# Scores stage: turned rows of x loaded from memory and normalised along the free axis, in place of transposes on TensorE

### What does this kernel compute?

```python
# B, S, DIM, H, HD = 16, 256, 512, 4, 128; E = 8 experts, top 2, and a shared one
def layernorm(x, eps=1e-5):
    return (x - mean(x, -1)) / sqrt(var(x, -1) + eps)

def xattn(x, ctx):                      # x is the layernorm of the input
    Q, K, V = (einsum('bshd,hde->bshe', t, Wh) for t in (x, ctx, ctx))
    scores = einsum('bshe,bthe->bhst', Q, K) / sqrt(HD)
    A = maximum(abs((scores * Dn).sum(axis=0)), 1.0)      # summed over the batch
    O = einsum('hst,bthe->bshe', A, V)
    Y = layernorm(O, eps=1e-3) * gn_gamma + gn_beta
    W = relu(x @ wg_w)                  # the gate
    return (W * Y) @ wo_w

x = x + tanh(g_xattn) * xattn(layernorm(x), ctx)
x = x + tanh(g_ffn) * moe(layernorm(x))
```

### What does the change do?

The kernel is also given x with each tile already turned (x_t). For every batch but the first, the turned tile is loaded beside the rows. The rows serve only for mean and variance; these, with the scale, are stored to DRAM as 4 numbers a partition and loaded back as one row of 512 numbers in every partition (spread, 256 KB). VectorE subtracts the mean and multiplies by the scale on the turned tile, in place. The splits into high and low read this tile rather than PSUM. The first batch is still transposed, into the gate's banks. The gate has two banks. Moments run three batches ahead rather than two, the low part of x goes ahead of that of q, and the loads of decay, Wh and the first context rows move one step later.

```diff
         ident, at_hi, at_lo, gates = keep["ident"], keep["at_hi"], keep["at_lo"], keep["gates"]
         x_in = sb("x_in", [P, 2, 2, DIM], F32)
-        xn = sb("xn", [P, 2, 2, DIM], F32)
+        xt_in = sb("xt_in", [P, 2, 2, KC, P], F32)
+        spread = sb("spread", [P, 2, 4 * P], F32)
+        first_rows = xt_in[:, 0, :, :, :].rearrange("p q c t -> p q (c t)")
         low = Region(keep["ring"], 0, 2 * EXW)
         xt_hi, xt_lo = low.take([2, 2, KC, P]), low.take([2, 2, KC, P])
         ct_in = sb("ct_in", [P, 2, H, S], F32)
...
         stats = sb("stats", [P, 2, 2, 6], F32)
         mv = sb("mv", [P, 2, 2, 2], F32)
         sd = sb("sd", [P, 2, 2], F32)
-        rstd = sb("rstd", [P, 2, 2], F32)
         eps = sb("eps", [P, 1], F32)
         warm = sb("warm", [P, 1], F32)
         decay = sb("decay", [P, 3, DIM], F32)
...
         masked = wg_in
         s_ps = pb("s_ps", [P, 3, DIM])
-        t_ps = pb("t_ps", [P, 2, DIM])
         q_ps = pb("q_ps", [P, 2, DIM])
-        w_ps = pb("w_ps", [P, DIM])
+        w_ps = pb("w_ps", [P, 2, DIM])
         consts_in, wg_loaded, decay_loaded = sem("consts_in"), sem("wg_loaded"), sem("decay_loaded")
         x_loaded = [sem("x_loaded0"), sem("x_loaded1")]
         ct_loaded = [sem("ct_loaded0"), sem("ct_loaded1")]
+        xt_loaded = [sem("xt_in_loaded0"), sem("xt_in_loaded1")]
+        stat_stored = [sem("stat_stored0"), sem("stat_stored1")]
+        spread_loaded = [sem("spread_loaded0"), sem("spread_loaded1")]
+        rstd_ready = sem("rstd_ready")
         gate_store = keep["gate_store"]
         g_made, g_high, g_split = sem("g_made"), sem("g_high"), sem("g_split")
...
             sp.dma_start(ident[:, :], io["ident"]).then_inc(consts_in, 16)
             sp.dma_start(wg_in[:, :, :], io["wg"]).then_inc(wg_loaded, 16)
+            sp.dma_start(ct_in[:, 0, :, :], io["ct_batch"](0)).then_inc(ct_loaded[0], 16)
+            sp.dma_start(gates[:, 0:2], io["gates"]).then_inc(gates_loaded, 16)
+            sp.dma_start(x_in[:, 1, :, :], io["x_batch"](1)).then_inc(x_loaded[1], 16)
+
             def step(b, k):
-                if not (isinstance(b, int) and b == 0):
-                    wait(sp, xn_ready, b - 1)
-                    sp.dma_start(x_in[:, k, :, :], io["x_batch"](b)).then_inc(x_loaded[k], 16)
-                wait(sp, ct_low, b - 1)
-                sp.dma_start(ct_in[:, k, :, :], io["ct_batch"](b)).then_inc(ct_loaded[k], 16)
                 if isinstance(b, int) and b == 0:
-                    sp.dma_start(gates[:, 0:2], io["gates"]).then_inc(gates_loaded, 16)
-                if isinstance(b, int) and b == 1:
+                    return
+                wait(sp, xt_low, 2 * b - 2)
+                sp.dma_start(xt_in[:, k, :, :, :], io["x_turned"](b)).then_inc(xt_loaded[k], 16)
+                if is_between(b, 0, B - 1):
+                    if isinstance(b, int) and b == 1:
+                        sp.wait_ge(xn_ready, 1)
+                    wait(sp, var_ready, b)
+                    sp.dma_start(x_in[:, 1 - k, :, :], io["x_batch"](b + 1)).then_inc(x_loaded[1 - k], 16)
+                if not (isinstance(b, int) and b == 1):
+                    wait(sp, ct_low, b - 2)
+                    sp.dma_start(ct_in[:, 1 - k, :, :], io["ct_batch"](b - 1)).then_inc(ct_loaded[1 - k], 16)
+                wait(sp, rstd_ready, b)
+                sp.dma_start(io["stat_store"](b), mv[:, k, :, :].rearrange("p q m -> p (q m)")).then_inc(stat_stored[k], 16)
+                sp.wait_ge(stat_stored[k], (b + k) * 8)
+                wait(sp, xn_ready, b - 1)
+                sp.dma_start(spread[:, k, :], io["stat_spread"](b)).then_inc(spread_loaded[k], 16)
+                if isinstance(b, int) and b == 2:
                     sp.dma_start(decay[:, :, :], io["decay"]).then_inc(decay_loaded, 16)
                     sp.dma_start(keep["wh"][:, :, :], io["wh"]).then_inc(mix_loaded, 16)
...
                     sp.dma_start(keep["slots"][:, :, :], io["blank"]).then_inc(keep["mix_consts"], 16)
             pairs(sp, B, 4, step)
+            sp.wait_ge(ct_low, B - 2)
+            sp.dma_start(ct_in[:, (B - 1) % 2, :, :], io["ct_batch"](B - 1)).then_inc(ct_loaded[(B - 1) % 2], 16)
             sp.wait_ge(keep["c_low"], 1)
             sp.dma_start(keep["c_in"][:, 0, :, :], io["c_batch"](2)).then_inc(keep["c_loaded"][0], 16)
...
             def xt_high_part(b, k):
                 for q in range(2):
-                    act.wait_ge(xt_made, 2 * b + q + 1)
-
+                    if isinstance(b, int) and b == 0:
+                        act.wait_ge(xt_made, q + 1)
+                        source = bank(w_ps, q).rearrange("p (k t) -> p k t", k=KC)
+                    else:
+                        act.wait_ge(xn_ready, b + 1)
+                        source = xt_in[:, k, q, :, :]
                     wait(act, gate_made, 2 * b - 2)
-                    act.activation(xt_hi[:, k, q, :, :], bank(t_ps, q).rearrange("p (k t) -> p k t", k=KC),
-                                   ACT.Copy).then_inc(xt_high, 1)
+                    act.activation(xt_hi[:, k, q, :, :], source, ACT.Copy).then_inc(xt_high, 1)
             def ct_high_part(b, k):
...
             def gate_out(b, q):
                 act.wait_ge(gate_made, 2 * b + q + 1)
                 wait(act, gate_store[q], 16 * b)
-                act.activation(w_out[:, q, :], w_ps[:, :], ACT.Relu).then_inc(gate_relu, 1)
+                act.activation(w_out[:, q, :], w_ps[:, q, :], ACT.Relu).then_inc(gate_relu, 1)
                 act.wait_ge(gate_relu, 2 * b + q + 1)
                 act.dma_start(io["gate_tile"](b, q), w_out[:, q, :]).then_inc(gate_store[q], 16)
...
             act.wait_ge(wg_loaded, 16)
             act.activation(wg_hi[:, :, :], wg_in[:, :, :], ACT.Copy).then_inc(wg_high, 1)
             ct_high_part(0, 0)
+            root(2, 0)
             def step(b, k):
                 if isinstance(b, int) and b == B - 4:
...
                         high = keep[{"wh": "wh_hi", "c_in": "c_hi"}[n]]
                         flat = [t[:, :, :] if n == "wh" else t[:, :, :, :] for t in (high, keep[n])]
                         act.activation(flat[0], flat[1], ACT.Copy).then_inc(mix_high, 1)
+                if is_between(b, 0, B - 1):
+                    xt_high_part(b + 1, 1 - k)
                 for i in range(2):
                     act.wait_ge(q_made, 2 * b + i + 1)
                     wait(act, s_added, b)
                     act.activation(q_hi[:, 2 * i:2 * i + 2, :], bank(q_ps, i).rearrange("p (h s) -> p h s", h=2),
                                    ACT.Copy).then_inc(q_high, 1)
                 if is_between(b, 0, B - 1):
-                    xt_high_part(b + 1, 1 - k)
                     ct_high_part(b + 1, 1 - k)
-                if is_between(b, 0, B - 2):
-                    root(b + 2, k)
-                if isinstance(b, int) and b == B - 1:
-                    gate_out(B - 2, 1)
-                else:
+                if not (isinstance(b, int) and b == 0):
+                    gate_out(b - 1, 1)
+                if is_between(b, 0, B - 1):
                     gate_out(b, 0)
-                if not isinstance(b, int) or b < B - 2:
-                    gate_out(b, 1)
+                if is_between(b, 0, B - 3):
+                    root(b + 3, 1 - k)
             pairs(act, B, 4, step)
...
             def moments(b, k, n):
                 dve.wait_ge(x_loaded[k], (b - k) * 8 + 16)
+                wait(dve, stat_stored[k], (b - 2 + k) * 8)
                 for q in range(2):
                     ins = dve.bn_stats(stats[:, k, q, :], x_in[:, k, q, :])
                 ins.then_inc(chain, 1)
...
                     ins = dve.bn_aggr(mv[:, k, q, :], stats[:, k, q, :])
                 ins.then_inc(var_ready, 1)
+            def normalise_rows():
+                dve.wait_ge(sd_ready, 1)
+                dve.reciprocal(mv[:, 0, :, 1], sd[:, 0, :]).then_inc(chain, 1)
+                dve.wait_ge(chain, 2)
+                for q in range(2):
+                    ins = dve.tensor_scalar(first_rows[:, q, :], x_in[:, 0, q, :], mv[:, 0, q, 0:1],
+                                            mv[:, 0, q, 1:2], ALU.subtract, ALU.mult)
+                ins.then_inc(xn_ready, 1)
+
+            def root_inverse(b, k):
+
+                dve.wait_ge(sd_ready, b + 1)
+                dve.reciprocal(mv[:, k, :, 1], sd[:, k, :]).then_inc(rstd_ready, 1)
+
             def normalise(b, k, n):
-                dve.wait_ge(sd_ready, b + 1)
-                dve.reciprocal(rstd[:, k, :], sd[:, k, :]).then_inc(chain, 1)
-                dve.wait_ge(chain, n + 2)
-                wait(dve, xt_made, 2 * b - 2)
-                for q in range(2):
-                    ins = dve.tensor_scalar(xn[:, k, q, :], x_in[:, k, q, :], mv[:, k, q, 0:1],
-                                            rstd[:, k, q:q + 1], ALU.subtract, ALU.mult)
-                ins.then_inc(xn_ready, 1)
+
+                dve.wait_ge(spread_loaded[k], (b + k) * 8)
```

(54 more changed lines are left out.)

### What does the profiler show before the change?

One profiled execution on the slowest core, in us unless ns is written; L12 is line 12 of the kernel. 1 busy time (PEld: TensorE's weight loads), 2 busy tenths in 40 slices (PEclk: granted clock), 3 DMA queues, 4 the chain that ended last, 5 costly groups with the idle time before them and its releaser, 6 DMA issues.

```text
span 1089.4 us, 21089 instructions
## 1 busy us (share of the span) xinstructions
PE 1036.3 (95%) x6586; PEld 935.6 (86%) x6586; DVE 576.5 (53%) x1092; ACT 480.0 (44%) x922; POOL 577.0 (53%) x533
## 2 busy tenths in 40 slices
PE   6999999799999998898999999999999999999995
PEld 4899988798899997788999999898888888888884
DVE  7767765367777776476555555443333333333331
ACT  3343445454565554344444444334434434444442
POOL 7889883567666766107776000125455455455442
PEclk7999999899999999699999999999999999999998
DMA  9989983458667759835589998758888888875654
GB/s 357 383 302 302 312 294 125 167 203 289 243 236 270 250 209 383 302 121 186 184 267 298 329 326 310 252 169 195 211 209 211 218 202 197 215 170 101 105 97 59
DMA packets 102675, 252.21 MB, mean 232 GB/s; under 512 B 13088, under 2 KB 21920, under 8 KB 101824
## 3 DMA queue, kind: packets, MB, share of 16 engines
q1 hardware_dynamic: 65760, 160.97, 43.7%
q0 software_dynamic: 24864, 64.46, 25.1%
q10 hardware_dynamic: 11968, 25.69, 6.6%
HBM read 146.34 MB, written 104.73 MB: 230 GB/s over the span
## 4 chain that ended last, share of the span: by engine, by line
PE 52%; DVE 2%; issue 1%; ACT 1%; DMA 0%; POOL 0%; POOLq 0%; DVEq 0%; ACTq 0%
PE mm_ps L1558 17%; PE mm_ps L1497 13%; PE mm_ps L1573 10%; PE mm_ps L1509 7%; PE x_ps L1525 3%; PE h_ps L1532 2%; DMA out_dram<-pair,slots 0%; DVE h L1348 0%; ACT L1149 0%; DVE experts_f L1327 0%; DVE a_split L1358 0%; DVE ring L1375 0%; ACT a_split L1158 0%; ACT ring L1169 0%; POOL out_dram L1474 0%
## 5 line engine op out<-in xcount | busy, mean ns | idle before, releaser
L1558 PE MATMUL mm_ps<-ring,xt 128*128 x1136 | 195.1, 324 | 0.0
L1497 PEld LDWEIGHTS mm_ps<-xt,ring 128*128 128x128 f32 x1408 | 183.8, 193 | 10.1 <-issue 1.8
L1558 PEld LDWEIGHTS mm_ps<-ring,xt 128*128 128x128 f32 x1136 | 185.8, 188 | 7.4 <-issue 1.9
L1497 PE MATMUL mm_ps<-xt,ring 128*128 128x256 f32 x1408 | 186.2, 285 | 1.3 <-PEq L552 0.8
L1380 DVE SCALAR_TENSOR_TENSOR h<-silu,mm_ps 128x352 f32<-128x352 f32 x71 | 37.0, 521 | 231.1 <-ACT silu L1182 231.1
L929 PE MATMUL y_ps<-ring 128*128 128x512 f32 x384 | 120.9, 428 | 2.9 <-DVE ring L819 2.7
L1573 PE MATMUL mm_ps<-ring,ht_split 128*128 (+1 forms) x426 | 117.7, 411 | 3.8 <-issue 0.7
L1509 PE MATMUL mm_ps<-ring,a_split 128*128 128x512 f32 x352 | 98.5, 398 | 4.7 <-DVE a_split L1358 3.5
L1474 POOL DMA_INDIRECT out_dram<-pair,slots x36 | 57.3, 1592 | 85.5 <-ACT pair L1200 58.4
L1573 PEld LDWEIGHTS mm_ps<-ring,ht_split 128*128 128x128 f32 (+1 forms) x426 | 75.8, 188 | 30.4 <-issue 18.4
L1462 POOL DMA_INDIRECT pair<-xn_s,slots x36 | 35.9, 997 | 121.6 <-issue 105.8
(11 more groups left out here) (188 smaller groups left out, 1911.0 us busy)
## 6 DMA issues: line engine op xcount, KB each, us to landing
ring<-expert_s SPq DMA_DIRECT2D x36, 640.0 KB, 5.7
x_in<-x_dram SPq DMA_DIRECT2D x32, 512.0 KB, 5.6
xt_s<-xt_split SPq DMA_DIRECT2D x32, 512.0 KB, 2.9
xt<-xt_s SPq DMA_DIRECT2D x32, 512.0 KB, 6.1
ring<-shared_s SPq DMA_DIRECT2D x4, 2112.0 KB, 10.1
pair<-gu_dram SPq DMA_DIRECT2D x24, 352.0 KB, 4.6
ct_in<-ctx_t_dram SPq DMA_DIRECT2D x16, 512.0 KB, 6.4
c_in<-ctx_dram SPq DMA_DIRECT2D x16, 512.0 KB, 4.2
```

The lines of the kernel that those rows point to most:

```text
L1497: mm = pe.matmul(gu_shared(k, side), ring[:, at:at + P], xt[b % 2][:, :, p, c * P:(c + 1) * P], start=(c == 0 and p == 0), stop=(c == KC - ...
L1558: mm = pe.matmul(gu_routed(k, side), xt[k][:, 0, p, c * P:(c + 1) * P], ring[:, bass.ds(r * EXW + at, INT)], start=(c == 0 and p == 0), st ...
```

### What were the times without the change?

| what | value |
|---|---|
| runs | 1089.69, 1092.35, 1092.59 us; median 1092.35 |
| the profiled execution, span | 1091.25 us, 1089.4 us |
| PE busy | 1036.3 us (95%) |
| PEld busy | 935.6 us (86%) |
| DVE, ACT, POOL busy | 576.5, 480.0, 577.0 us |
| HBM read, written | 146.34, 104.73 MB |

### What did the forecast say?

VectorE, at 11.1 us a batch, was to replace TensorE as the limit while the splits last: 1092.4 + 7 - 4 + 4 for the start, about 1099, shaded to 1098 us, range 1082 to 1110.

### Did it help?

The kernel now needs 6.6% more time.

The changed kernel takes 1162.7 us (1158.9 to 1168.8, 4 runs) against 1091.3 us: a ratio of 1.066, interval 1.0603 to 1.0717, so 71 us slower.

The account below looks back on a forecast made before the run.

Parts of the forecast that it names:

- the length of a batch, 11.1 us: Scores stage: VectorE's batch summed as 7.9 + 1.4 + 0.5 low part + 0.8 its added wait + 0.5 dependencies.
- waits for GpSimd: VectorE operations with all operands in memory wait during GpSimd's weight splits; such work rises from about 2.2 to 4.9 us undisturbed.
- 0.5 for dependencies: Term of 0.5 us a batch for dependencies in VectorE's predicted 11.1 us a batch.
- 4 us for the start: Start: gate weights' low part stands behind third-batch moments, first normalisation behind store and spread load; 4 us added.
- TensorE's side: Scores stage: eight matmuls a batch go, 0.13 us each, so 1.0 us a batch and about 15 us in all.
- VectorE's operations: Two whole 1024-wide operations at 1.67 us each, 3.35 us, replace two 512-wide normalisations at 0.98 us each.
- VectorE's limit: VectorE replaces TensorE as limit while the splits last, some twelve batches: plus 0.6 us each, 7 us.
- Extra bytes: Extra DMA, 0.75 MB a batch on 309 GB/s at a share of 0.91, also stretches the splits.
- The batches after GpSimd's splits: The four batches without splits gain 1 us each, minus 4 us.

### Why the prediction had the direction and missed the size

The prediction was 1098 us, 6 us slower than before, in a range up to 1110. Measured were 1162.7 us, 71 us slower.

**Main cause.** The statistics of a batch travel through DRAM: store, wait, load. In the changed kernel the reciprocal of batch b+3 stands behind the normalisation of batch b+2, which waits for the spread rows of b+2. So in one batch store 3.35, load 7.0 and two operations 5.4 us came one after another, 16 us, where a batch took 10.6 us before; eight rounds in the middle of the stage took 14.4 us on average. With the spread rows loaded from a constant row, without waiting for the store, and every operation and byte kept, those rounds took 11.1 us and the kernel 1127.1 us: 36 of the 71 us are that dependence. Of the rest, 22 us went when the spread row was read as neighbouring numbers and turned x and the spread rows were no longer loaded (1105.0 us).

**The step that failed** is the length of a batch, 11.1 us, taken as a sum of VectorE's work and its waits for GpSimd. The prediction had the store and the spread load as a delay at the start alone, and never asked what has to be finished before the next store can leave. Rounds took 14.4 us, and from 100 to 150 us VectorE was busy 36.8 us, less than the 37.8 before: it waited for the spread rows and for the context. With the wait for the store taken away the rounds were 11.1 us, as in the prediction; so what its sum left out is a path that closes on itself through two transfers, 3.2 us a round. That the 11.1 us came out so well is in part luck: VectorE was then busy 42.5 of 50 us, 9.5 us a round where the sum has 10.6 and 0.5 for dependencies, and the two added operations were priced too low.

**The first rounds** failed it too. The prediction added 4 us for the start. The first scores matmul started at 24.87 us before and at 33.13 us after, 8.3 us: the low part of q, which the scores wait for, stands behind the first spread load, the normalisation and the low part of x. And the loss went on: by the fifth q, the first product of the fifth batch, the changed kernel was 34 us late (98.06 us against 64.45). Two of the 2 KB stores in these rounds held SyncE for 9.9 and 9.2 us. Even without the wait for the store it was 19 us late there, of 26 us in all, which is why rounds of 11.1 us gave 1127.1 us and not 1098. Without the loads of turned x and spread rows it was 11 us late there. In these rounds SyncE also issues the loads for the later stages; no run took those away, so their share is open.

**TensorE's side** brought nothing. The prediction took 1.0 us a batch off TensorE for the eight transposes. They are gone, but TensorE was busy only 39.5 us from 100 to 150 us, where it had been busy all 50.

**A second hold-up beside the first.** Moving the reciprocal ahead of the normalisation, which takes the two operations out of the path, gave 7 us only (1155.7). In six of nine rounds of the changed kernel SyncE's wait for the 2 KB store ended 0.2 us after ScalarE had got the 512 KB of context, so an earlier store could gain little: it took 10.3 us in place of 3.35 and still landed with the context. SyncE, waiting for it, issued no load, so the next context came late. With the store given to ScalarE it was 1142.7 us, and the store still took 9.0 us. The Trainium skill, "DMA: Bandwidth & Descriptors", section "Queues, rings and completion order", says that a DMA's semaphore increment lands only after every earlier write from that DMA engine, across its queues. The trace agrees, in that the wait for the store ends with the earlier context load on either queue (119.36 and 119.55 us on SyncE's, 117.33 and 117.42 us with ScalarE's); no run here tells this from plain load on the engines, whose share was 0.87 and 0.91.

**VectorE's operations: right in kind, undersized.** The prediction priced each of the two at 1.67 us with waits; they took 2.17 and 2.34 us on average, and 1.97 us at the least, where the context's low part of the same width takes 1.22 us. The reason is the spread row, of which every fourth number is read: with neighbouring numbers they took 1.19 us at the least. With the wait for the store taken away, cutting one of them took 16 us off (1127.1 to 1111.2 us), the step alone 11.5 us (to 1115.6); while the wait was there, cutting one took nothing (1155.7 to 1154.5). So VectorE's limit, which the prediction put first and at 7 us, comes second, and one operation less is worth more than that. The Trainium skill, "SBUF — State Buffer", section "Door 1: The DMA port swizzle", says that SBUF has 16-byte lines and that an access which crosses to a new line pays; a step of four float32 does so each time, and the two durations agree. It also counts a step of 4 float32 as free, and there the measurement decides: 2.0 us against 1.2.

**GpSimd.** The same waits as before are seen (3.30 us for an operation of 2.0 while a weight split of 2.80 us ran). The prediction made them the reason for the loss. They are there, and they follow GpSimd's load: with the added loads gone GpSimd was busy 44.5 us from 100 to 150 us in place of 39.8, and the second of the two operations took 3.20 us on average in place of 2.33. But in the changed kernel they lengthen a path that is slow without them, and their share wasn't measured by itself. The splits ended at 184 us rather than 173. Behind them the stores stood 11.5 to 12.0 us apart, against 15.6 on average from 66 to 191 us, and took 1.4 to 2.8 us. So GpSimd's transfers and the waits for it seem to be part of the length of the path; no run took them away.

**Extra bytes.** The prediction named them without a term. Without the wait for the store, loading no turned x and no spread rows after the second batch took 7 us off (1127.1 to 1120.1). The mix stage started only 0.3 us earlier in the profile, as the 8.2 us won by the fifth q were lost again in the rounds behind it, which were 1.0 us longer.

**The batches after GpSimd's splits** were to gain 1 us each. In the trace the four rounds behind them take 15.0, 9.7, 10.2 and 15.0 us from q to q, against 10.6: two gain 0.9 and 0.4 us, and two lose 4.4 us each.

**What stays open.** With neighbouring numbers, constant rows and few loads, the kernel was still 1.0% slower than before (interval 0.5 to 1.5%). In its profile it was 13 us late by the fifth q (scores at 28.53 us, 4 us late), and its next eight rounds took 10.4 us, less than the 10.6 before. So what is left lies in the first rounds, and its cause was not tried. Nor was the clock. In the changed kernel TensorE was busy 13.9 of the 20 us before 60 us, and the granted clock was 0.72 from 60 to 100 us, where it was 1.00 in the kernel before; at 109 us a gate of 12 matmuls took 4.72 us instead of 2.91. From 60 to 210 us ScalarE's high part of x waited last for a gate in 3 of 10 rounds (18.6 us), so there the clock can have counted.

### What carries over to other kernels?

When a change sends a small result through memory, follow the path until it meets itself: which instruction has to end before the next store can leave, and what the issuing queue can't do while it waits. Price the store by the large transfers around it, 3 to 10 us here for 2 KB, not by its size. A busy sum is a lower bound for a round; ask for the longest closed path as well. Look at the first rounds by themselves, as half of the loss lay there. And before paying for a broadcast row lay it out so that the numbers read together lie together.

### What was not expected of the hardware?

- A VectorE tensor_tensor of 128x1024 float32 took 1.96 to 2.01 us with one operand at a step of 16 bytes, and 1.19 us with neighbouring numbers, both broadcast over the four chunks. The broadcast itself cost nothing against the 1.22 us of the operation without one.
- A 2 KB store took 3.35 us until its waiter went on when issued 7.9 us after a 512 KB load on the same queue, 10.3 us when issued 3.4 us after one, and 9.0 us when another engine issued it 3.2 us after one. In all three its waiter went on 0.1 to 0.2 us after ScalarE had got what that load brought.
- With 768 KB a batch less to load, VectorE's operations got slower, 3.20 us on average in place of 2.33 for one of them, while GpSimd was busy 44.5 of 50 us in place of 39.8.
- Taking 2 us of VectorE work a batch away was worth 1 us in all with the store's wait in place and 16 us without it.
